# Gates of three batches made during the norms and held in PSUM; batch 0's scan output finished by tiles in the last scan steps

### What does this kernel compute?

```python
h = layernorm(x) * (1 + ca) + sa
xn = layernorm(h) * ln_gamma + ln_beta
delta = sigmoid(xn @ w_delta + b_delta)
B_t = xn @ w_in + b_in
gate = sigmoid(xn @ w_gate + b_gate)
h_t = tanh((h_{t-1} * delta_t) @ A + B_t)          # over 512 tokens
x = x + ga * ((h_t @ C) * gate + h)
h2 = layernorm(x) * (1 + cb) + sb
scores = softmax(h2 @ classifier.T)                # top 6 of 40 by scores + bias
ffn = sum over chosen experts of weight * (silu(h2 @ Wg.T) * (h2 @ Wu.T)) @ Wd.T, plus h2 * (weights of the 8 identities)
x = x + gb * ffn
```

### Which lines change?

The gate products of batches 0, 1 and 2 are made between the transposes and projections of the norms, each into a PSUM bank of its own (512 columns), where they stay; ScalarE takes their sigmoids in scan step 0 (batch 0) and in steps 13 to 16 (batches 1 and 2). The side work keeps 12 transposes and 10 half gates; 21 of these 22 pieces run in the scan's first 21 rounds, one is left for behind it, and the side banks go from six to four. In the last two scan rounds TensorE makes tiles 0 and 1 of batch 0's output instead of gates, and VectorE gates and adds them there; tiles 2 and 3 follow behind the last steps, before the verdict is taken. Batch 0's sum and statistics stand in `x_all` instead of `h_all`. Its norm, transposes and `h2` go in two halves. One residual addition of batch 7 moves behind the scan, and the second part of `make_ga` and its eviction move to other places in the norms. Some fillers (`keep_warm`, products of zeros) are replaced by the held gates.

```diff
@@ -64,7 +64,8 @@
...
         SCAN = (0, 1)
-        SIDE = (2, 3, 4, 5, 6, 7)
+        SIDE = (4, 2, 7, 5)
+        HELD_B = (5, 3, 6)
         GATE_B, UP_B = (0, 1), (2, 3, 4, 5)
@@ -73,7 +74,7 @@
...
         ROWS_B = (6, 7, 1, 5)
-        GA_B = (3, 4)
+        GA_B = 4
...
@@ -340,22 +350,29 @@
...
-        N_WEIGHTS, N_GATES = 3 * PAIRS // 4, 2 * B
-        SIDE_WORK = [("weights", n) for n in range(N_WEIGHTS)] + [("gate", n) for n in range(N_GATES)]
+        HELD = len(HELD_B)
+        N_WEIGHTS, N_GATES = 3 * PAIRS // 4, 2 * (B - HELD)
+        SIDE_WORK = [("weights", n) for n in range(N_WEIGHTS)] + [("gate", n) for n in range(2 * HELD, 2 * B)]
         NS = len(SIDE)
...
             kind, m = SIDE_WORK[n]
-            return (side_lo, m + 1) if kind == "weights" else (side_gate, m + 1)
+            return (side_lo, m + 1) if kind == "weights" else (side_gate, m - 2 * HELD + 1)
...
         RES_FULL = 2
-        RES_ALL = RES_FULL + 2 * (B - RES_FULL)
-        N_IN_SCAN = SWEEP_STEPS - 1
-        LATE_BANK = (3, 4, 5, 6, 2)
-        assert len(SIDE_WORK) - N_IN_SCAN == len(LATE_BANK)
+        RES_IN_SCAN = RES_FULL + 2 * (B - RES_FULL) - 1
+        Y0_B = (3, 6, 5)
+        N_IN_SCAN = SWEEP_STEPS - 3
+        LEFT = range(N_IN_SCAN, len(SIDE_WORK))
+        x1_first = x_all[:, 0, :, :]
+        def x1_home(n):
+            return x1_first if n == 0 else h_all[:, n, :, :]
@@ -403,6 +420,7 @@
...
                     if n == 0 and g == 0:
+                        sp.wait_ge(res_done, RES_IN_SCAN + 1)
                         for k in range(EARLY, FIRST):
...
@@ -531,6 +551,8 @@
...
+                if n == B - 1:
+                    pool.wait_ge(res_done, RES_IN_SCAN + 1)
                 pool.wait_ge(v_done, n + 1)
@@ -582,10 +604,11 @@
...
-            pool.wait_ge(res_done, RES_ALL)
+            pool.wait_ge(res_done, RES_IN_SCAN)
             prepare_rstd(0)
...
             prepare_rstd(1)
+            residual_add(B - 1, 256, 256)
             pool.wait_ge(weight_done, 1)
...
@@ -664,12 +687,12 @@
...
                 affine(i * 2 + 2, 0)
+            take_ga(0)
             second(B - 2, 0)
             affine(B - 3, 1)
-            take_ga(0)
+            take_ga(1)
             affine(B - 2, 0)
             affine(B - 1, 1)
-            take_ga(1)
             act.wait_ge(small_done, 1)
@@ -678,26 +701,36 @@
...
+            def take_gate(n):
+                m = SIDE_WORK[n][1]
+                half = 256 * (m % 2)
+                act.wait_ge(side_mm, n + 1)
+                a.activation(xn_all[:, m // 2, half:half + 256], bank[:, SIDE[n % NS], 0:256], ACT.Sigmoid).then_inc(side_gate, 1)
+            def take_held(b, cols):
+                act.wait_ge(held_mm, b + 1)
+                a.activation(xn_all[:, b, cols], bank[:, HELD_B[b], cols], ACT.Sigmoid).then_inc(held_gate, 1)
             for n in range(SWEEP_STEPS):
...
                 a.activation(H4[:, :, place(k), :], by_group(bank[:, SCAN[n % 2], 0:COLS]), ACT.Tanh).then_inc(step_h, 1)
-                if n > 0:
-                    kind, m = SIDE_WORK[n - 1]
+                if n == 0:
+                    take_held(0, slice(0, 512))
+                elif n <= N_WEIGHTS:
+                    m = SIDE_WORK[n - 1][1]
                     act.wait_ge(side_mm, n)
-                    src = bank[:, SIDE[(n - 1) % NS], :]
-                    if kind == "weights":
-                        a.activation(w_hi[:, m // 4, 4 * (m % 4):4 * (m % 4) + 4, :].rearrange("p k d -> p (k d)"),
-                                     src, ACT.Identity).then_inc(side_hi, 1)
-                    else:
-                        half = 256 * (m % 2)
-                        a.activation(xn_all[:, m // 2, half:half + 256], src[:, 0:256], ACT.Sigmoid).then_inc(side_gate, 1)
-            for n in range(N_IN_SCAN, len(SIDE_WORK)):
-                m = SIDE_WORK[n][1]
-                act.wait_ge(side_mm, n + 1)
-                half = 256 * (m % 2)
-                a.activation(xn_all[:, m // 2, half:half + 256], bank[:, LATE_BANK[n - N_IN_SCAN], 0:256],
-                             ACT.Sigmoid).then_inc(side_gate, 1)
+                    a.activation(w_hi[:, m // 4, 4 * (m % 4):4 * (m % 4) + 4, :].rearrange("p k d -> p (k d)"),
+                                 bank[:, SIDE[(n - 1) % NS], :], ACT.Identity).then_inc(side_hi, 1)
+                elif n <= N_IN_SCAN:
+                    take_gate(n - 1)
+                if N_WEIGHTS < n <= N_WEIGHTS + 2 * (HELD - 1):
+                    h = n - N_WEIGHTS - 1
+                    take_held(1 + h // 2, slice(256 * (h % 2), 256 * (h % 2) + 256))
+            for n in LEFT:
+                take_gate(n)
             a.activation(warm[:, 2:3], minus_half[:, 0:1], ACT.Exp)
@@ -778,10 +811,16 @@
...
-            act.wait_ge(res_done, RES_ALL)
+            act.wait_ge(res_done, RES_IN_SCAN)
             keep_y(2)
             keep_y(3)
-            prepare_h2(0, 0)
+            for part in range(2):
+                act.wait_ge((zt_half, zt_mm)[part], 1)
+                a.activation(h2t[0][:, 256 * part:256 * (part + 1)], bank[:, ZT0_B[part], 256 * part:256 * (part + 1)], ACT.Identity,
+                             bias=now_mod[:, 0:1], scale=now_mod[:, 1:2]).then_inc((h2_half, h2t_done)[part], 1)
+            act.wait_ge(h2_half, 1)
+            act.wait_ge(h2t_done, 1)
+            a.activation(h2_hi[:, 0, :], h2t[0][:, :], ACT.Identity).then_inc(h2_hi_done, 1)
             keep_y(4)
@@ -930,6 +969,21 @@
...
+            def first_v(tiles, at):
+                cols = slice(tiles.start * P, tiles.stop * P)
+                return v.tensor_tensor(v_t[:, tiles, :].rearrange("p j d -> p (j d)"), bank[:, at, cols], xn_all[:, 0, cols], ALU.mult)
+            def first_x1(tiles):
+                return v.tensor_tensor(x1_first[:, tiles, :], v_t[:, tiles, :], h_all[:, 0, tiles, :], ALU.add)
+            def first_stats(tiles):
+                for j in range(tiles.start, tiles.stop):
+                    last = v.bn_stats(stats[:, j, :], x1_first[:, j, :])
+                return last
             def make_v(n):
@@ -952,6 +1006,20 @@
...
                     v.tensor_reduce(differ_p[:, :], differ[:, :], AX, ALU.max).then_inc(step_in, 1)
+                if n == SWEEP_STEPS - 3:
+                    dve.wait_ge(y_part, 1)
+                    dve.wait_ge(held_gate, 1)
+                    first_v(slice(0, 1), Y0_B[0]).then_inc(v_part, 1)
+                    dve.wait_ge(v_part, 1)
+                    dve.wait_ge(res_done, 1)
+                    first_x1(slice(0, 1)).then_inc(x1_part, 1)
+                if n == SWEEP_STEPS - 2:
+                    dve.wait_ge(y_part, 2)
+                    first_v(slice(1, 2), Y0_B[1]).then_inc(v_part, 1)
+                    dve.wait_ge(x1_part, 1)
+                    first_stats(slice(0, 1))
+                    dve.wait_ge(v_part, 2)
+                    first_x1(slice(1, 2)).then_inc(x1_part, 1)
                 if n == N_WEIGHTS + 2:
@@ -963,12 +1031,16 @@
...
                                     w_hi[part].rearrange("p k d -> p (k d)").bitcast(F32), ALU.subtract).then_inc(side_lo, 1)
+            dve.wait_ge(y_mm, 1)
+            first_v(slice(2, 4), Y0_B[-1]).then_inc(v_done, 1)
             dve.wait_ge(verdict_mm, 1)
             v.tensor_copy(again[:, :], bank[0:1, SCAN[0], 0:1]).then_inc(verdict, 1)
-            dve.wait_ge(side_gate, 2)
-            dve.wait_ge(y_mm, 1)
-            make_v(0).then_inc(v_done, 1)
+            dve.wait_ge(v_done, 1)
+            first_x1(slice(2, 4)).then_inc(x1_done, 1)
+            dve.wait_ge(x1_part, 2)
+            first_stats(slice(1, 2))
+            dve.wait_ge(x1_done, 1)
+            first_stats(slice(2, 4)).then_inc(var3_done, 1)
             dve.wait_ge(verdict, 1)
...
@@ -1166,19 +1242,19 @@
...
-            dve.wait_ge(res_done, RES_ALL)
-            dve.wait_ge(v_done, 1)
-            v.tensor_tensor(h_all[:, 0, :, :], v_t[:, :, :], h_all[:, 0, :, :], ALU.add).then_inc(x1_done, 1)
-            prepare_stats(0)
             prepare_moments(0)
-            dve.wait_ge(side_gate, N_GATES)
+            dve.wait_ge(held_gate, 3)
+            dve.wait_ge(x1_done, 1)
             prepare_v(1)
+            dve.wait_ge(res_done, RES_IN_SCAN)
+            dve.wait_ge(v_done, 2)
+            v.tensor_tensor(h_all[:, 1, :, :], v_t[:, :, :], h_all[:, 1, :, :], ALU.add).then_inc(x1_done, 1)
             dve.wait_ge(rstd3_done, 1)
             for j in range(NT):
-                done = v.tensor_scalar(z[:, j, :], h_all[:, 0, j, :], rs3[:, j:j + 1], mr3[:, j:j + 1], ALU.mult, ALU.add)
-            done.then_inc(z_done, 1)
-            dve.wait_ge(v_done, 2)
-            v.tensor_tensor(h_all[:, 1, :, :], v_t[:, :, :], h_all[:, 1, :, :], ALU.add).then_inc(x1_done, 1)
+                done = v.tensor_scalar(z[:, j, :], x1_first[:, j, :], rs3[:, j:j + 1], mr3[:, j:j + 1], ALU.mult, ALU.add)
+                if j % 2:
```

(90 more changed lines are left out.)

### Where does the old version spend its time?

How to read it: one execution, slowest core, us unless ns; L and a number is a source line. 1 busy time by engine, 2 the same in 40 slices (tenths; PEclk the granted TensorE clock), 3 DMA queues, 4 the chain that set the end, 5 groups by cost and what they waited for, 6 DMA issues and landing times.

```text
span 386.0 us, 6185 instructions
## 1 busy us (share of the span) xinstructions
PE 367.1 (95%) x1768; PEld 285.8 (74%) x1768; DVE 282.6 (73%) x766; ACT 247.5 (64%) x469; POOL 250.6 (65%) x287
## 2 busy tenths in 40 slices
PE   8378899999999999999999999999999999999995
PEld 5343387887768878878887888888878887888883
DVE  5898567266799769776967795698669866967663
ACT  4799665457847675757585577648675757555551
POOL 4687866526968656855776586568656856666562
PEclk9959999999999999999999999999999999999998
DMA  7891000000595961893199149914971695189401
GB/s 213 162 191 37 1 0 2 2 2 9 170 205 123 222 134 33 185 213 68 37 221 210 34 94 222 183 28 102 220 150 29 147 214 111 34 192 212 87 3 28
DMA packets 27627, 43.70 MB, mean 113 GB/s; under 512 B 2813, under 2 KB 8128, under 8 KB 27592
## 3 DMA queue, kind: packets, MB, share of 16 engines
q1 hardware_dynamic: 26856, 42.10, 52.4%
q10 hardware_dynamic: 736, 1.18, 1.0%
HBM read 40.64 MB, written 2.64 MB: 112 GB/s over the span
## 4 chain that ended last, share of the span: by engine, by line
PE 83%; ACT 5%; DVE 3%; issue 1%; POOL 1%; POOLq 0%; DVEq 0%; ACTq 0%
PE bank L1420 23%; PE bank L1422 22%; PE bank L1421 22%; PE bank L1336 2%; ACT xn_all L639 2%; PE bank L1355 2%; PE bank L1310 2%; PE bank L1404 2%; ACT h_all L631 2%; PE bank L1330 1%; PE bank L1315 1%; PE bank L1396 1%; PE bank L1416 1%; PE bank L1290 1%; PE bank L1440 1%
## 5 line engine op out<-in xcount | busy, mean ns | idle before, releaser
L568 POOL TENSOR_TENSOR act_lo<-gu_raw,act_hi 128x512 fp32r<-128x512 f32 x127 | 164.9, 1304 | 89.4 <-ACT act_hi L741 82.1
L1103 DVE TENSOR_TENSOR bank<-gu_raw,bank 128x512 f32<-128x512 f32 x125 | 86.3, 691 | 62.1 <-ACT gu_raw L748 35.2
L741 ACT ACTIVATE act_hi<-gu_raw 128x512 fp32r<-128x512 f32 x128 | 80.4, 628 | 53.6 <-DVE gu_raw L1124 43.6
L748 ACT ACTIVATE gu_raw<-bank 128x512 f32<-128x512 f32 x128 | 75.3, 589 | 46.7 <-PE bank L1422 46.4
L1420 PE MATMUL bank<-h_hi,w_hi 128*128 128x512 f32 x254 | 103.5, 408 | 0.7 <-DVE gu_raw L1124 0.6
L1422 PE MATMUL bank<-h_hi,w_lo 128*128 128x512 f32 x254 | 100.6, 396 | 0.0
L1421 PE MATMUL bank<-h_lo,w_hi 128*128 128x512 f32 x254 | 100.5, 396 | 0.0
L1420 PEld LDWEIGHTS bank<-h_hi,w_hi 128*128 128x128 f32 x254 | 47.8, 188 | 13.2 <-DVE gu_raw L1124 1.6
L1422 PEld LDWEIGHTS bank<-h_hi,w_lo 128*128 128x128 f32 x254 | 47.8, 188 | 11.4
L1421 PEld LDWEIGHTS bank<-h_lo,w_hi 128*128 128x128 f32 x254 | 47.8, 188 | 9.8
L1420 PE MATMUL bank<-act_hi,w_hi 128*128 128x512 f32 x128 | 51.1, 399 | 0.1
(11 more groups left out here) (184 smaller groups left out, 510.1 us busy)
## 6 DMA issues: line engine op xcount, KB each, us to landing
scan_in<-kept_w SPq DMA_DIRECT2D x16, 512.0 KB, 13.3
route_own<-kept_w SPq DMA_DIRECT2D x16, 512.0 KB, 13.7
x_all<-kept_w SPq DMA_DIRECT2D x14, 512.0 KB, 6.0
rows_room<-kept_w SPq DMA_DIRECT2D x14, 512.0 KB, 9.8
gu_raw<-_L_ffn_gate_up_proj_dram SPq DMA_DIRECT2D x4, 512.0 KB, 9.7
rows_room<-kept_w SPq DMA_DIRECT2D x8, 256.0 KB, 7.1
out_dram<-dn_raw SPq DMA_DIRECT2D x15, 128.0 KB, 2.3
x_all<-in_L_attn_x_dram ACTq DMA_DIRECT2D x8, 128.0 KB, 5.3
```

The lines of the kernel that those rows point to most:

```text
L568: g.tensor_tensor(act_lo[:, p % 4, :], act4[:, p % 4, :], act_hi[:, p % 4, :].bitcast(F32), ALU.subtract).then_inc(lo_done, 1)
L741: a.activation(act_hi[:, slot, :], act4[:, slot, :], ACT.Identity).then_inc(hi_done, 1)
L748: a.activation(silu_g[:, q % 3, :], bank[:, GATE_B[p % 2], :], ACT.Silu).then_inc(silu_done, 1)
L1103: v.tensor_tensor(bank[:, UP_B[p % 4], :], silu_g[:, q % 3, :], bank[:, UP_B[p % 4], :], ALU.mult).then_inc(gated_done, 1)
```

### How fast was the old version?

| | before |
|---|---|
| median of 3 executions | 386.68 us (386.43 to 387.66) |
| profiled execution, own time | 387.78 us |
| its span | 386.0 us |
| TensorE busy | 367.1 us (95%) |
| VectorE busy | 282.6 us (73%) |
| ScalarE busy | 247.5 us (64%) |
| GpSimd busy | 250.6 us (65%) |
| mean granted TensorE clock | 0.984 |

### What did the forecast say?

The prediction took the kernel around the change to be bound first by TensorE, then by a chain over all engines. Its terms, 0.45 + 1.6 + 0.2 - 0.2 = 2.05 us less, gave 384.6 us, between 383.3 and 386.3.

### What happened to the run time?

New time over old: 0.9963, so close to no change.

The changed kernel took 385.79 us (median of 20 executions, 384.7 to 387.1) against 387.14 us (386.43 to 388.08) before: a ratio of 0.9963, with an interval of 0.9953 to 0.9974, or about 1.4 us less.

A forecast was written before the change was run, and what follows sets the result against it.

The forecast's parts named there:

- half of the output under the last steps: Behind the last tanh: gating and adding half the output under the last two steps leaves about 3.5 us of 5.1, 1.6 less.
- the sum: All ahead of the expert stage: 0.45 + 1.6 + 0.2 - 0.2 = 2.05 us less.
- 0.45 us from the emptied scan steps: Last two scan steps: without gates between their products they take about 0.45 us less.
- The estimate of 1.06 us for a step: Last scan steps: product, tanh and multiplication of the state alone would take about 1.06 us, where starts were 1.29 apart.
- 0.2 us from halves: Ahead of the first expert product: norm and transposes in halves may save 0.2 us more.
- The scan's start: At the scan's start: batch 2's gate takes more of TensorE than the filler it replaces, costing about 0.2 us.
- The way to the other side: Behind the scan: TensorE gaps drop the clock to 1.2 GHz, some 3 us more, about 387.9 us; slower with 0.07.

The follow-up runs named there:

- a variant whose profile caught it: The changed kernel, with GpSimd's low part of batch 0's sixth expert pair waiting for batch 1's route bias addition on VectorE: 385.23 us, ratio 0.9959.

### Why the direction was right and the size was not

The prediction was 2.05 us less, all of it ahead of the experts. The profiles show 1.84 us there, and the measured times 1.4 us.

- **Main cause.** The gain comes from the order behind the scan, not from the work under it. In the changed kernel TensorE makes batch 0's output right behind the last step, ahead of the one gate that is left and of the verdict, and VectorE adds and takes statistics while the verdict's branch is on its way. With all four tiles made behind the scan, but this order kept, the first expert product started at 85.73 us, against 85.74 us in the whole change and 87.58 us before. With the order put back as well it started at 86.82 us: the order carries 1.09 of the 1.84 us. The halves of norm, transposes and h2 carry 0.47 us more (86.21 us without them). The rest, some 0.3 us, was there with the order put back too, as its moments ended at 81.56 us and those of the kernel before at 81.89: 0.13 of these 0.33 us stood already where the output is gated, and 0.20 came between the gating and the addition, where the branch no longer stands.
- **The order alone is worth little.** In the kernel before, with the output made and gated ahead of the gate and the verdict and nothing else changed, the first expert product moved by 0.27 us only. VectorE idled 0.92 us at the branch ahead of the addition, and the moments ended just 0.27 us earlier. Batch 1's gating, behind the gates that were left, ended at 83.52 us where the norm started at 83.53, so it would have held the norm next; this is read from one execution and was not tested by itself.
- **The step that failed: half of the output under the last steps shortens the chain.** The way from the last tanh to the moments fell from 5.09 to 3.34 us, a little more than the 1.6 us of the sum, but it was 3.73 us with no tile made under the steps: most of it is the order, and the branch that no longer stands ahead of the addition. And the little that the tiles save does not reach the experts, since the norm does not start when the moments end. It waits in VectorE's queue behind batch 1's residual addition, which waits for batch 1's output on TensorE, and GpSimd's small product beside that addition takes 0.65 us instead of 0.20. So the norm started 2.35 us behind the moments where it was 1.90, a loss of 0.45 us that the sum did not have. With that addition behind the norm, GpSimd's product took 0.20 us and the norm started at 81.94 us instead of 82.39. In that execution the clock was low (0.56 to 0.58 from 80 to 84 us), and what this is worth in time was not seen.
- **A mis-sized term: 0.45 us from the emptied scan steps.** It was 0.23 us up to the last tanh. The estimate of 1.06 us for a step was read where TensorE was busy up to the step's product. Behind an idle time of 0.24 us (0.47 without tile work on TensorE) that product takes 0.49 us instead of 0.39, and a step takes 1.18 us, with and without tile work on VectorE.
- **A mis-sized term: 0.2 us from halves.** From the norm's end to the first expert product it went from 2.68 to 2.23 us, since the first transposes start at 83.14 us, before the norm ends at 83.51; without halves they started at 83.63.
- **The scan's start** was to cost 0.2 us; up to the product of the third last step the changed kernel is 0.13 us later. That was about right.
- **Luck in the sum.** The errors have both signs. Up to the first expert product the terms measure 1.75 us on the way to the moments, 0.23 in the emptied steps and 0.45 by the halves, less 0.13 at the scan's start and less the 0.45 that was not in the sum: 1.85 us. That the 2.05 came this near is in part luck. And 384.6 us counts from 386.68, the median of three executions; the 20 executions that the change is set against have 387.14.
- **The way to the other side** was a granted clock of 1.2 GHz behind the scan, at some 3 us. It happens, at a smaller price. TensorE is idle 1.26 us there, which it was not before. In the changed kernel's own profile the clock stayed at 1.0, but six of its 20 executions had a mean granted clock of 0.977 or 0.978; in 41 executions of the kernel before, taken beside the experiments, none was below 0.980. In a variant whose profile caught it, the clock was 0.51 to 0.64 from 80 to 84 us, three output sets took 4.54 us instead of 2.92, and the execution was about 1.1 us longer than its neighbours. With nine products of zeros in that variant's idle time none of six executions was long, and all lay within 0.4 us. This speaks for the idle time as the cause, but does not show it: the counts are small, the two sets ran on different chips, and with all four tiles behind the scan, where TensorE is idle for 1.25 us at the same place, none of ten executions had a mean clock below 0.979.
- **Why 1.4 us were measured and not 1.84.** Single executions scatter by two things that have to be told apart. VectorE's addition of the route bias for batch 1 and GpSimd's low part of an expert product meet within 0.01 us; the addition takes 0.33 us if it begins first and 1.46 us if it doesn't. In nine profiled executions of the two kernels and their variants the stretch from the first expert product to the end took about 298.4 us with the long addition and 297.2 to 297.5 us with the short one. With GpSimd made to wait for the addition, no execution at the higher mean clock (0.984 or 0.985) lay outside 384.9 to 385.3 us. Both kernels have the long addition in their profile, and both fall into groups: the executions of the kernel before lie at 386.4 to 386.7 and at 387.6 to 388.1 us, ten in each group. Of the changed one's 20, four lie at 384.7 to 384.9, thirteen at 385.6 to 385.9, and three at 385.45, 386.85 and 387.1 us. The two groups are 1.7 to 1.9 us below those of the kernel before. The low clock is in the changed kernel alone, of these two. Its six executions of 0.977 or 0.978 took 385.6 to 385.8 us; six in 20, at about 1 us each, are 0.3 of the missing 0.4 us. This last sum is an estimate: it takes it that those six had the short addition, and only the profiled executions show which of the two befell them. What made the two at 386.85 and 387.1 us longest was not seen.

The Trainium skill says, in "SBUF — State Buffer", section "SBUF: two separate sides", that VectorE and GpSimd have one pair of ports in common, which whoever starts first holds for the whole instruction, VectorE with two SBUF inputs included where the GpSimd operation reads SBUF. The traces agree: an addition of 0.33 us took 1.46 us behind a GpSimd operation of 1.29 us, and that operation took 1.46 us behind the addition.

### What carries over to other kernels?

A chain that got shorter is worth only what the next operation in the same engine's queue lets through: look at what stands ahead of it in program order and what that waits for, before crediting work that was moved away. Where the work behind a loop competes in one queue, its order can be worth more than its amount. And when work is taken out of TensorE's queue, look at the idle time that it leaves: here three of eight executions were long with a gap of 1.26 us, and none of six with nine products of zeros in it, at no cost in time.

### What did the runs show of the hardware that was not expected?

- After an idle time of 1.26 us, with none above 0.96 us in the 50 us before it, the granted clock fell to the lower level (0.51 to 0.64 over 4 us) in one profiled execution and stayed at 1.0 in that of the changed kernel. By the mean clock three of eight executions of the one variant fell (0.977 against 0.984 to 0.985), none of six with the gap filled, and none of ten of a variant with a gap of 1.25 us. What decides it is open.
- A meeting of VectorE and GpSimd within 0.01 us decides over 1.1 us of a span of 384: 383.0 and 384.1 with the first expert product at 85.73 and 85.74.
- VectorE idled 0.92 us between the verdict's copy and the next operation where the branch had nothing to hide behind; behind an addition and statistics 0.27 us were left.
